# First token tile of the window attention in another order, and more products of constants on TensorE at the start

## The diff under test

The load of token tile 1 moves behind the first two weight chunks, the query bias and the rotation tables; the biases of key and value get a load of their own behind it. In step 1 VectorE rotates the query as soon as it is biased, and then the key, each over its own 512 columns (`rotate_first`). TensorE computes the first half of the value product of tile 0 in step 1 and the second half behind the transposes of its query and key, and then the scores, ahead of the first projection of tile 1. The first modulation job moves from step 2 to step 3. TensorE multiplies a tile of ones by itself 13 times before it waits for its tables, and the identity by itself 24 times (8 before) ahead of the first modulation column and 6 times (4 before) ahead of the steps.

```diff
@@ -297,12 +298,13 @@
                     sp.dma_start(urgent[n][:, at], part_source(part)[:, at]).then_inc(urgent_loaded[2 * n + half], 16)
                     if n == 0 and half == 0:
                         load_first(0)
-            load_first(1)
             weights.load(sp, 0)
-            weights.load(sp, 1)
-            sp.dma_start(bqkv[:].rearrange("p a b -> p (a b)"), dram["b_qkv0"].partition_broadcast(P)).then_inc(const_loaded, 16)
+            sp.dma_start(bqkv[:, 0], dram["b_qkv0"][0:D].partition_broadcast(P)).then_inc(const_loaded, 16)
             sp.dma_start(cos[:], dram["cos"]).then_inc(const_loaded, 16)
             sp.dma_start(sin[:], dram["sin"]).then_inc(const_loaded, 16)
+            weights.load(sp, 1)
+            load_first(1)
+            sp.dma_start(bqkv[:, 1:3].rearrange("p a b -> p (a b)"), dram["b_qkv0"][D:3 * D].partition_broadcast(P)).then_inc(bias_loaded, 16)
             weights.load(sp, 2)
...
         def scalar(act, beside):
-            act.dma_start(turned[:], dram["vectors"]).then_inc(turned_loaded, 16)
-            act.dma_start(common.ident[:], dram["ident"]).then_inc(ident_loaded, 16)
+            act.dma_start(turned[:], dram["vectors"]).then_inc(tables_loaded, 16)
+            act.dma_start(common.ident[:], dram["ident"]).then_inc(tables_loaded, 16)
...
+            def add_bias(w, p, n):
+                wait(dve, qkv_mm, 3 * w + n + 1)
+                if w == 0 and n == 0:
+                    dve.wait_ge(const_loaded, 48)
+                if w == 0 and n == 1:
+                    dve.wait_ge(bias_loaded, 16)
+                to = (qk[:, 0:D], qk[:, D:2 * D], v[:, p])[n]
+                dve.tensor_tensor(to, ps_mm[:, n % 2, :], bqkv[:, n, :], ALU.add).then_inc(qkv_out, 1)
+
+            def rotate_first(n):
+
+                heads, half = slice(8 * n, 8 * n + 8), slice(n * D, (n + 1) * D)
+                dve.wait_ge(qkv_out, n + 1)
+                dve.tensor_tensor(rot_h[:, heads, 0, :], qk_h[:, heads, 1, :],
+                                  sin[:, 0:DH // 2].unsqueeze(1).to_broadcast([P, 8, DH // 2]), ALU.mult).then_inc(rope_part, 1)
+                dve.tensor_tensor(rot_h[:, heads, 1, :], qk_h[:, heads, 0, :],
+                                  sin[:, DH // 2:DH].unsqueeze(1).to_broadcast([P, 8, DH // 2]), ALU.mult).then_inc(rope_part, 1)
+                dve.tensor_tensor(qkr[:, half].rearrange("p (h d) -> p h d", d=DH), qk[:, half].rearrange("p (h d) -> p h d", d=DH),
+                                  cos[:].unsqueeze(1).to_broadcast([P, 8, DH]), ALU.mult).then_inc(rope_part, 1)
+                dve.wait_ge(rope_part, 3 * (n + 1))
+                i = dve.tensor_tensor(qkr[:, half], qkr[:, half], rot[:, half], ALU.add)
+                if n == 1:
+                    i.then_inc(rope_done, 1)
+
+            def first_step():
+
+                add_bias(0, 0, 0)
+                rotate_first(0)
+                weights.rest_lo(dve, 0)
+                add_bias(0, 0, 1)
+                rotate_first(1)
+                split_rows(1, 1)
+                weights.rest_lo(dve, 1)
+                add_bias(0, 0, 2)
+
+            def maxima(w):
+                wait(dve, score_mm, w + 1)
+                dve.tensor_reduce(negmax[:], ps_s[:].rearrange("p a (h k) -> p (a h) k", k=P), AX.X, ALU.max,
+                                  negate=True).then_inc(max_done, 1)
+
+            def probabilities(w):
+                for i in range(2):
+                    heads = slice(4 * i, 4 * i + 4)
+                    wait(dve, exp_done, 2 * w + i + 1)
+                    dve.reciprocal(rsum[:, heads], sums[:, heads]).then_inc(rsum_done, 1)
+                    wait(dve, rsum_done, 2 * w + i + 1)
+                    dve.tensor_tensor(pr[:, heads], pr[:, heads], rsum[:, heads].unsqueeze(2).to_broadcast([P, 4, P]),
+                                      ALU.mult).then_inc(pr_done, 1)
+
             def step(s_):
                 w1, p1, _ = back(s_, 1)
                 w2, p2, _ = back(s_, 2)
                 w3, p3, k3 = back(s_, 3)
...
@@ -569,38 +626,24 @@
                     if w3 == N - 1:
                         beside(dve)
                 if live(w1, N):
-                    wait(dve, qkv_mm, 3 * w1 + 1)
                     wait(dve, rope_done, w1)
-                    if w1 == 0:
-                        dve.wait_ge(const_loaded, 48)
-                    dve.tensor_tensor(qk[:, 0:D], ps_mm[:, 0, :], bqkv[:, 0, :], ALU.add).then_inc(qkv_out, 1)
-                    if w1 == 0:
-                        weights.rest_lo(dve, 0)
-                        split_rows(1, 1)
+                    add_bias(w1, p1, 0)
                 for t, w0 in stage0(s_ - 1)[1:]:
                     split_rows(t, w0)
                 if s_ in REST_NEXT:
                     next_weights.rest_lo(dve, REST_NEXT[s_])
-                if live(w2, N):
-                    wait(dve, score_mm, w2 + 1)
-                    dve.tensor_reduce(negmax[:], ps_s[:].rearrange("p a (h k) -> p (a h) k", k=P), AX.X, ALU.max,
-                                      negate=True).then_inc(max_done, 1)
-                if s_ in WEIGH_AT:
+                if w2 == 0:
+                    probabilities(w2)
+                elif live(w2, N):
+                    maxima(w2)
+                if s_ in WEIGH_AT and w2 != 0:
                     weigh(WEIGH_AT[s_])
                 if live(w1, N):
-                    wait(dve, qkv_mm, 3 * w1 + 2)
-                    dve.tensor_tensor(qk[:, D:2 * D], ps_mm[:, 1, :], bqkv[:, 1, :], ALU.add).then_inc(qkv_out, 1)
+                    add_bias(w1, p1, 1)
                 for t, _ in stage0(s_):
                     normalise(t)
-                if live(w2, N):
-
-                    for i in range(2):
-                        heads = slice(4 * i, 4 * i + 4)
-                        wait(dve, exp_done, 2 * w2 + i + 1)
-                        dve.reciprocal(rsum[:, heads], sums[:, heads]).then_inc(rsum_done, 1)
-                        wait(dve, rsum_done, 2 * w2 + i + 1)
-                        dve.tensor_tensor(pr[:, heads], pr[:, heads], rsum[:, heads].unsqueeze(2).to_broadcast([P, 4, P]),
-                                          ALU.mult).then_inc(pr_done, 1)
+                if live(w2, N) and w2 > 0:
+                    probabilities(w2)
                 if live(w1, N):
 
                     wait(dve, qkt_mm, 2 * w1)
@@ -611,16 +654,16 @@
                                       sin[:, DH // 2:DH].unsqueeze(1).to_broadcast([P, 16, DH // 2]), ALU.mult).then_inc(rope_part, 1)
                     dve.tensor_tensor(qkr[:].rearrange("p (h d) -> p h d", d=DH), qk[:].rearrange("p (h d) -> p h d", d=DH),
                                       cos[:].unsqueeze(1).to_broadcast([P, 16, DH]), ALU.mult).then_inc(rope_part, 1)
-                    wait(dve, qkv_mm, 3 * w1 + 3)
                     wait(dve, pv_mm, w1 - 1)
-                    dve.tensor_tensor(v[:, p1], ps_mm[:, 0, :], bqkv[:, 2, :], ALU.add).then_inc(qkv_out, 1)
-                    wait(dve, rope_part, 3 * w1 + 3)
+                    add_bias(w1, p1, 2)
+                    wait(dve, rope_part, 3 * w1 + 6)
                     dve.tensor_tensor(qkr[:], qkr[:], rot[:], ALU.add).then_inc(rope_done, 1)
-                    if w1 == 0:
-                        weights.rest_lo(dve, 1)
-                        weights.rest_lo(dve, 2)
+                if w2 == 0:
+                    weigh(WEIGH_AT[s_])
                 for t, w0 in stage0(s_)[:1]:
                     split_rows(t, w0)
+                if w3 == 0:
+                    finish_job(0)
                 if live(w3, N):
                     wait(dve, out_mm, w3 + 1)
                     dve.tensor_tensor(gated[:], ps_mm[:, 1, :], gate[:], ALU.mult).then_inc(gated_done, 1)
...
                     dve.tensor_tensor(xo[:, p3], gated[:], xres[:, p3], ALU.add).then_inc(x1_done, 1)
-                if s_ in JOB_AT:
+                if s_ in JOB_AT and w2 != 0:
                     finish_job(JOB_AT[s_])
                 if s_ == 2:
                     weights.rest_lo(dve, 3)
@@ -638,8 +681,10 @@
                 step(s_)
 
         def tensor(pe, beside):
-            pe.wait_ge(ident_loaded, 16)
-            pe.wait_ge(turned_loaded, 16)
+            pe.wait_ge(const_set, 3)
+            for _ in range(13):
+                pe.matmul(ps_t[:, 0, 0:P], ones[:], ones[:], start=True, stop=True)
+            pe.wait_ge(tables_loaded, 32)
             pe.transpose(ps_mod[:, 0:TURNED_ROWS], turned[:], common.ident[0:TURNED_ROWS, 0:TURNED_ROWS]).then_inc(turned_mm, 1)
 
             def keep_running(products):
...
@@ -681,14 +726,17 @@
                                 c == 0, c == C - 1)
                 mm.then_inc(qkv_mm, 1)
 
-            def project_first(n):
+            def project_first(n, chunks=range(C)):
 
                 pe.wait_ge(weights.loaded[n], 16)
-                for c in range(C):
+                if n == 2:
```

(50 more changed lines are left out.)

## The computation

```python
ada = silu(context) @ W_ada + b_ada          # shift, scale, gate, ...
x = rmsnorm(group_x, scale1) * (1 + sc_msa) + sh_msa
xw = x.reshape(B * nw, 128, D)               # D = 512
qkv = xw @ W_qkv + b_qkv
q, k, v = split(qkv, 3)
q, k = rope(q), rope(k)                      # x * cos + rotate_half(x) * sin, 8 heads of 64
attn = softmax(q @ k.T / sqrt(64))
o = attn @ v
o = o @ W_out + b_out
x = res + g_msa * o
...                                          # feed-forward, then the second block with full attention
```

## Where the time went without the edit

| what | value |
|---|---|
| time, median of 3 | 1032.94 us (1032.7 to 1033.61) |
| the profiled execution's own time | 1030.33 us |
| span of its slowest core (7) | 1028.4 us |
| spans of its 8 cores | 1010.1 to 1028.4 us |
| TensorE busy | 998.1 us (97%) |
| VectorE busy | 643.3 us (63%) |
| ScalarE busy | 424.2 us (41%) |
| share of the chain that ended last | PE 88%, DVE 4%, DMA 3% |
| PEclk, slices 1 to 8 of 40 | 9, 8, 8, 8, 8, 8, 8, 9 |
| core 7: granted clock until 23 us, 25 to 180 us, from 190 us | 1.00, 0.81, 1.00 |
| core 3: granted clock 60 to 180 us | 1.00 |
| core 7: DMA share 15 to 20, 20 to 25, 25 to 30 us | 1.00, 0.90, 0.99 |

### Profiler output for the unedited kernel

How to read it: one execution, slowest core, us unless ns; L and a number is a source line. 1 busy time by engine, 2 the same in 40 slices (tenths; PEclk the granted TensorE clock), 3 DMA queues, 4 the chain that set the end, 5 groups by cost and what they waited for, 6 DMA issues and landing times.

```text
span 1028.4 us, 13377 instructions; the slowest of 8 cores (1010.1 to 1028.4 us)
## 1 busy us (share of the span) xinstructions
PE 998.1 (97%) x5033; PEld 732.8 (71%) x5033; DVE 643.3 (63%) x945; ACT 424.2 (41%) x1003; POOL 281.7 (27%) x208
## 2 busy tenths in 40 slices
PE   5899999999999999999999999999999999999998
PEld 4578887787787888888888888887878644444343
DVE  2887876878774563324424335546989866576795
ACT  3353433465654431221222113233542466666674
POOL 0011001021201130202202111232240299988601
PEclk9888888999999999999999999999999999999998
DMA  8904011321223800300120051088776505210101
GB/s 254 274 11 133 32 51 42 113 66 52 73 83 77 261 17 4 94 20 11 52 61 11 13 147 66 1 163 191 154 148 161 116 1 105 50 41 1 53 1 41
DMA packets 44106, 83.44 MB, mean 81 GB/s; under 512 B 4330, under 2 KB 4798, under 8 KB 43843
## 3 DMA queue, kind: packets, MB, share of 16 engines
q1 hardware_dynamic: 41924, 78.48, 28.6%
q10 hardware_dynamic: 2118, 4.11, 1.9%
HBM read 58.84 MB, written 15.80 MB: 73 GB/s over the span
## 4 chain that ended last, share of the span: by engine, by line
PE 88%; DVE 4%; DMA 3%; SPq 2%; ACT 1%; issue 1%; DVEq 0%; ACTq 0%
PE psum L72 20%; PE psum L74 19%; PE psum L73 19%; PE psum L1712 7%; PE psum L1153 6%; PE psum L1733 6%; PE psum L1717 2%; PE psum L732 2%; PE psum L771 2%; DMA all_kst<-qkv_fl 2%; PE psum L713 2%; DMA win_wqkv_raw<-in_w_qkv 1%; PE psum L750 1%; PE psum L697 1%; ACT win_pr L428 1%
## 5 line engine op out<-in xcount | busy, mean ns | idle before, releaser
L1172 DVE TENSOR_REDUCE all_mx<-psum 128x1 f32<-128x512 f32 x256 | 161.7, 682 | 52.2 <-PE psum L1153 51.4
L1646 ACT ACTIVATE l_prob<-psum 128x512 f32<-128x512 f32 x256 | 130.9, 616 | 59.5 <-PE psum L1712 59.1
L979 DVE CAST ff_gh<-ff_g 128x512 fp32r<-128x512 f32 x64 | 34.9, 545 | 176.4 <-ACT ff_g L943 173.7
L943 ACT ACTIVATE ff_g<-psum,l_cols 128x512 f32<-128x512 f32 x64 | 44.1, 690 | 242.2 <-PE psum L74 242.2
L1625 POOL TENSOR_TENSOR l_acc<-l_acc,l_prob 128x2048 f32<-128x2048 f32 x27 | 126.4, 4681 | 7.7 <-ACT l_prob L1646 4.2
L72 PE MATMUL psum<-l_rows_hi,l_w_lo 128*128 128x512 f32 x208 | 82.6, 397 | 0.0
L73 PE MATMUL psum<-l_rows_lo,l_w_hi 128*128 128x512 f32 x208 | 81.3, 391 | 0.0
L74 PE MATMUL psum<-l_rows_hi,l_w_hi 128*128 128x512 f32 x208 | 81.3, 391 | 0.0
L72 PE MATMUL psum<-win_wqkv_hi,win_hl 128*128 128x512 f32 x180 | 78.0, 433 | 0.8 <-issue 0.8
L1153 PE MATMUL psum<-all_kst,all_qst 96*128 96x512 f32 x192 | 74.5, 407 | 2.3 <-DMA all_kst<-qkv_fl 1.3
L72 PE MATMUL psum<-ff_w_hi,ff_gl 128*128 128x512 f32 x192 | 75.7, 394 | 0.0
(11 more groups left out here) (231 smaller groups left out, 2135.4 us busy)
## 6 DMA issues: line engine op xcount, KB each, us to landing
ff_w_raw<-in_w_ff SPq DMA_DIRECT2D x5, 1024.0 KB, 17.7
win_xw<-in_x SPq DMA_DIRECT2D x16, 256.0 KB, 3.0
win_xres<-in_x SPq DMA_DIRECT2D x16, 256.0 KB, 2.9
x<-win_xo SPq DMA_DIRECT2D x16, 256.0 KB, 2.0
ff_xw<-x SPq DMA_DIRECT2D x16, 256.0 KB, 2.6
ff_xres<-x SPq DMA_DIRECT2D x16, 256.0 KB, 5.4
x<-ff_xo SPq DMA_DIRECT2D x16, 256.0 KB, 2.0
qkv_xw<-x SPq DMA_DIRECT2D x16, 256.0 KB, 5.7
```

Source lines behind the costliest of these rows:

```text
L943: act.activation(g[:, c_ % 2], ps_f[c_ % 2], ACT.Gelu_apprx_tanh, bias=cols[:, COL["b_ff1"] + c_:COL["b_ff1"] + c_ + 1]).then_inc(gelu_don ...
L979: dve.tensor_copy(gh[:, p], g[:, p]).then_inc(gh_done, 1)
L1172: dve.tensor_reduce(self.mx[:, p, col:col + 1], self.bank(at), AX.X, ALU.max).then_inc(self.done, 1)
L1646: act.activation(prob[:, kt % RING, h], ps_st[:, count(item, U, HG * kt + h) % BANKS, :], ACT.Exp).then_inc(exp_done, 1)
```

## Forecast, written ahead of the run

Loads were taken to set the pace until about 34 us, in a kernel with TensorE busy 97% of the span. Terms 3.1 - 1 + 1.7 = 3.8 us slower gave 1036.7 us, range 1024 to 1041.

## Timing with the edit

Slower: a run takes 0.6% more time than it did.

| what | before | after |
|---|---|---|
| time, median | 1033.14 us | 1039.59 us |
| ratio | | 1.006, 95% interval 1.0046 to 1.0074 |
| the profiled execution's own time, and its slowest core's span | 1030.33, 1028.4 us (core 7) | 1039.2, 1037.4 us (core 0) |
| TensorE busy | 998.1 us | 1009.9 us |

The account below looks back on a forecast made before the run.

Parts of the forecast that it names:

- The late tile would land near 24.5 us: Load of token tile 1, behind some 2.3 MB of other loads at 3.4 us per MB, lands near 24.5 us.
- ScalarE's unchanged order would hold the first projection until 26.0: At the start, square of tile 1 stays ahead of shift of tile 0; first projection starts near 26.0, 6 us late.
- The first bias would be late by 3.1 us: VectorE starts on the query at 29.7 us instead of 26.59, 3.1 us late; the lag persists to 60 us.
- 1.7 us for a slow TensorE after it had idled: TensorE idles from about 19 to 26 us before the first projection; 1.7 us charged for slower products.
- Extra products of constants would bring nothing: Early TensorE products before the modulation columns, which wait for VectorE and the loads anyway: given nothing.
- Rotating query and key apart and putting half the value product around the transposes win back about 1 us: In the first 60 us, the new order of rotation and value product was to gain about 1 us.
- The other side of the forecast: Altered start keeps cores out of the 0.81 clock from 23 to 182 us: about 1024.7 us; faster had 0.31.
- The rival that blamed the cores at 0.81 for the loss: Theory 2 of the experiments: the many products of constants bring cores into the 0.81 stretch; no chance given.
- the one that blamed the new order for the whole: Theory 3 of the experiments: VectorE's new order from step 2, weighing and rest ahead of output, costs the time; no chance given.

## Review

### Why the prediction came out right in direction and short in size

The main cause of the measured loss is one load: the change moved the load of token tile 1 behind two weight chunks, and ScalarE squares tile 1 before it shifts tile 0, for which TensorE's first projection waits. Some cores spend about 160 us at a granted clock of 0.81 (the lower clock below), the others do not (full clock), and the two kinds are compared apart. With that load alone put back, the changed kernel's cores end 8.1 us (lower clock) and 8.2 us (full clock) sooner, at 1027.0 and 1013.2 us against 1028.5 and 1013.9 before the change. All else in the change is thus a gain of about 1 us, which the interval of the ratio of times (0.9953 to 1.0072) cannot tell from nothing.

The forecast was 1036.7 us, 3.8 us slower, from 1032.94; measured were 1039.59, 6.5 us over the median of before. The first bias in the points below is VectorE's addition of the bias to the query of tile 0. Point by point:

- The late tile would land near 24.5 us. It landed at 24.42 on the slowest core and between 21.6 and 24.7 on all eight. Right for the slowest core.
- ScalarE's unchanged order would hold the first projection until 26.0. It started at 25.64. With the shift put ahead of the square and the loads left late, it started at 19.78 on core 1, and the cores ended 6.2 and 5.0 us sooner. Right, and shown by that run.
- The first bias would be late by 3.1 us, plus 1.7 us for a slow TensorE after it had idled. On the slowest core it came at 31.59 instead of 26.59, 5.0 us late, and on the mean of the cores 4.9. Right in sum. TensorE idled for 7.19 us, its granted clock fell to 0.50, which is the 1.2 GHz level, and the four products took 5.91 us instead of 3.70; from 30 to 32 us, with products running, the clock was back at 0.96. The Trainium skill, in "TensorE: Matmul & The Clock Gate", section "What's actually happening", says that the array's default state is throttled and that activity releases it; by that rule, the trace agrees. What this slow projection alone is worth in the end is not shown. Twenty more products in the idle stretch made the cores end 1.1 and 1.0 us sooner, but the first bias came no earlier with them (30.0 against 30.1 us on the mean of the cores).
- Extra products of constants would bring nothing. Without them the cores ended at 1036.0 and 1021.0 us instead of 1035.1 and 1021.4. Right.
- "Rotating query and key apart and putting half the value product around the transposes win back about 1 us" is the step that failed; it had no row behind it. Against before, the first bias moved by 4.9 us and the cores by 6.6 and 7.5, so 1.7 to 2.6 us more were lost behind it, not 1 won. The run with the early load says the same from the other side: its first bias is 2.3 us earlier than before, and its cores only 1.5 and 0.7 us sooner. So from the first bias on, the new order costs roughly 1 to 2.5 us.

The traces show where. From the first bias to the first score product of tile 2, the cores at full clock took 49.1 to 49.8 us before (51.5 on one of six), and 51.9 and 50.1 after; from there to the end they took 937.6 to 940.9 before and 938.0 and 940.2 after, so nothing more is lost. Core 0 before, and core 6 after:

```profile
24.28 0.69 DVE L576 TENSOR_TENSOR win_qk<-psum,win_bqkv 128x512 f32<-128x512 f32 x1 [6.81 <-DMA win_sin<-in_sin]
```
```profile
45.70 0.66 PE L750 MATMUL psum<-all_ident,win_pr 128*128 128x128 f32 x4 [2.88 <-DVE win_pr L602]
...
73.38 1.16 PE L732 MATMUL psum<-win_qkt 64*128 64x128 f32 x16
```
```profile
28.11 0.69 DVE L570 TENSOR_TENSOR win_qk<-psum,win_bqkv 128x512 f32<-128x512 f32 x1 [4.25 <-PE psum L737]
```
```profile
35.90 1.79 PE L757 MATMUL psum<-all_ident,win_qkr 128*128 128x128 f32 x8 [2.24 <-DVE win_qkr L583]
...
56.37 0.62 PE L72 MATMUL psum<-win_wqkv_hi,win_hl 128*128 128x512 f32 x1 [2.52 <-DVE win_hl L561]
...
80.03 1.16 PE L778 MATMUL psum<-win_qkt 64*128 64x128 f32 x16
```

In the new order TensorE waits there for the rotated key (1.55 us on the slowest core, 2.24 on core 6) and for the rests of tile 2, which VectorE makes after a weighing of 2.8 us (1.70 and 2.52 us). The order before had waits of its own, 2.88 us for the probabilities at 45.70 on core 0. What differs is the work that runs when the clock falls behind them. On core 6 after (us, busy time of PE, PEld, DVE, ACT and POOL, PEclk, DMA share, GB/s), behind the wait for the rotated key, and on core 0 after, behind the wait for the rests:

```profile
36.00:38.00 2.00, 2.00 (x9) 1.82 (x10) 1.97 (x3) 0.87 (x2) 0.00 (x0) 0.53 0.99 377
```
```profile
62.00:64.00 2.00, 2.00 (x6) 1.34 (x4) 0.38 (x1) 0.00 (x0) 0.46 (x1) 0.50 0.00 0
```

In the second stretch seven products that come 0.26 us apart just before came 0.43 us apart. Each such fall has a price. In the profiled executions of the changed kernel, of the one without the extra products and of the one with twenty more, a core at the lower clock took 51.6 us from the first bias to that score product when the clock did not fall to 0.50 again (4 cores), 52.9 to 53.0 when it fell once (8 cores) and 54.2 when it fell twice (4 cores); a core at full clock took 50.1 with one fall (2 cores) and 51.8 to 51.9 with two (6 cores). So a fall costs 1.3 us at the lower clock and 1.8 at full clock. Before, the clock fell in this part too, near 50 us on five of eight cores, behind the wait for the probabilities and beside transposes and the value product, and it cost little: 49.1 us on core 1 with it and on core 0 without it. The only core at full clock on which it did not fall behind the first bias in the new order, with the early load, took 48.8 us. That hints that the order by itself does win a little, as forecast, but it is one core. What decides whether the clock falls is not shown: the same wait of 2.24 us left core 7 after at 1.00.

The other side of the forecast was 1024.7 us, if the start kept the cores out of the stretch at 0.81, which had lasted until 182 us by the forecast and until 188 us in the trace. The start did not keep them out. In the profiled execution six of eight cores had the stretch, two of eight before. Yet with like clock the loss is the same, 6.6 and 7.5 us, and taking out the added products left 18 of 32 cores in it. What sends a pair of cores there is not shown. Whether a late first projection makes it more frequent stays open: none of 13 executions of the changed kernel, of the one without the extra products and of the one with twenty more was free of it, against 8 of 30 before, 2 of 9 with the late load alone in the kernel before, 2 of 9 with the late load and ScalarE's order turned round, and 1 of 9 with the load put back.

The rival that blamed the cores at 0.81 for the loss is thus out, and so is the one that blamed the new order for the whole; the new order, with the clock that falls to 0.50 behind its waits, is the part that the forecast missed.

### What to carry to other kernels

A load may move back in its queue only as far as its first reader in program order allows, on every engine: find that reader, and all that stands behind it in its program, before the queue is sorted by need. Here the tile was not needed by the first projection, but an engine that reads it runs ahead of the operation that is. Where two orders of one stage are compared, look at what each waits for first: part of the slack that hid a late load in the old order (the sine table until 26.6 us on the slowest core) was gone in the new one, and the late load then cost 8 us instead of 3 to 4. And look at what TensorE runs right behind each of its waits: the long products of the next projection paid for a fallen clock, while transposes hardly did.

### What the runs showed of the hardware

The stretch at a granted 0.81 did not follow the work that TensorE had. It began near 24 us on core 7 before and near 34 us on core 0 after, and ended near 188 and 194, about 160 us later, in the midst of an unbroken run of products, whereafter the clock was 1.00. For 100 to 180 us, core 0 and then core 6 of the same execution after, both with TensorE busy nearly all the time (us, busy time of PE, PEld, DVE, ACT and POOL, PEclk, DMA share, GB/s):

```profile
100.00:180.00 80.00, 80.00 (x436) 64.82 (x435) 59.29 (x96) 32.95 (x113) 8.40 (x14) 0.81 0.14 50
```
```profile
100.00:180.00 80.00, 79.31 (x487) 61.10 (x486) 67.18 (x110) 35.90 (x130) 8.03 (x12) 1.00 0.12 40
```

It comes to a pair of cores at a time, while the other pair of its die can stay at 1.00: before, cores 6 and 7 ended at a mean clock of 0.966 and 0.967, cores 4 and 5 at 0.995 and 0.994. The Trainium skill, in "TensorE: Matmul & The Clock Gate", section "Seeing it yourself", says that a peak-current limiter takes a whole die to 13/16 of the clock when a third core of it starts dense products, and holds it while the load lasts; the level agrees with this trace, the whole die and the duration do not, and the measurement decides.

The granted clock in the first microseconds did not tell what a product took. On core 0 after, the 13 products of ones at 1.05 us took 5.63 us, 0.43 each, and the 24 of the identity from 7.94 took 5.56, 0.23 each, while the granted clock of the profile read 1.00 in both stretches. By our estimate the first ran at the 1.2 GHz level, for their length is 1.9 times that of the later ones, close to the ratio of the clock's two levels (1.2 and 2.4 GHz).

```profile
0.00:8.00 8.00, 5.83 (x28) 5.64 (x29) 0.00 (x0) 1.28 (x1) 0.47 (x7) 1.00 0.60 165
8.00:14.00 6.00, 6.00 (x56) 6.00 (x55) 4.90 (x11) 0.82 (x3) 0.80 (x2) 1.00 1.00 294
```
